# Two cross-attention stages on eight cores: first weights on a second DMA queue, context columns in halves, block four's key half split earlier

**Trace summary.** The page is one execution under the profiler, slowest core; times in us unless marked ns, Lnnn a source line. Parts: engine busy times, 40 slices in busy tenths (PEclk is TensorE's granted clock), DMA queues, the critical chain, the costliest instruction groups (busy, mean ns, idle before and its releaser), DMA issues.

```text
span 213.7 us, 5465 instructions; the slowest of 8 cores (212.9 to 213.7 us)
## 1 busy us (share of the span) xinstructions
PE 205.7 (96%) x1391; PEld 184.5 (86%) x1391; DVE 163.0 (76%) x384; ACT 143.1 (67%) x305; POOL 129.7 (61%) x199
## 2 busy tenths in 40 slices
PE   6999999999999999999999999999999999989994
PEld 5767778899899999999898688899998999979884
DVE  1399869889999696888836688899999968774442
ACT  3477378688888584877747556589888768664440
POOL 1019459769989575738921793358898767529100
PEclk9999999999999999999999999999999999999999
DMA  5993899884658634363300047845553071100000
GB/s 79 282 332 97 206 271 305 220 216 156 144 155 206 158 111 143 102 134 116 100 3 0 0 64 221 239 124 150 140 131 100 0 192 47 64 2 0 3 0 25
DMA packets 11756, 26.91 MB, mean 126 GB/s; under 512 B 1456, under 2 KB 6336, under 8 KB 11728
## 3 DMA queue, kind: packets, MB, share of 16 engines
q1 hardware_dynamic: 11728, 26.57, 46.2%
HBM read 26.42 MB, written 0.15 MB: 124 GB/s over the span
## 4 chain that ended last, share of the span: by engine, by line
PE 85%; DMA 6%; issue 2%; DVE 2%; ACT 2%; POOL 1%; SPq 0%; DVEq 0%; ACTq 0%; POOLq 0%
PE cmix_ps L1115 22%; PE scores_ps L985 16%; PE g_ps L985 8%; PE pT_ps L1090 7%; PE x_ps L1126 7%; PE q_bank L985 7%; PE pT_ps L985 5%; DMA raw_kq<-weights 4%; PE cmix_ps L985 2%; DMA raw_kq<-first_weights 2%; PE q_bank L1011 2%; PE pT_ps L1098 2%; PE q_bank L1204 2%; PE pT_ps L1327 1%; PE x_ps L985 1%
## 5 line engine op out<-in xcount | busy, mean ns | idle before, releaser
L369 POOL TENSOR_TENSOR w_kq_parts<-raw_kq,w_kq_parts 128x256 fp32r<-128x256 f32 x64 | 47.2, 769 | 19.6 <-ACT w_kq_parts L462 18.7
L369 POOL TENSOR_TENSOR w_vo_parts<-raw_vo,w_vo_parts 128x256 fp32r<-128x256 f32 x72 | 50.9, 738 | 11.1 <-ACT w_vo_parts L462 11.0
L1115 PE MATMUL cmix_ps<-probsT,c_parts 128*128 128x256 f32 x384 | 49.8, 285 | 0.4 <-ACT probsT L505 0.4
L1115 PEld LDWEIGHTS cmix_ps<-probsT,c_parts 128*128 128x128 f32 x384 | 47.5, 191 | 0.9 <-issue 0.6
L490 ACT ACTIVATE cT_raw<-scores_ps,softmax_stats 128x512 f32<-128x512 f32 x33 | 22.7, 690 | 8.6 <-DVE softmax_stats L731 7.7
L722 DVE TENSOR_REDUCE softmax_stats<-scores_ps 128x1 f32<-128x512 f32 x33 | 22.5, 682 | 2.8 <-PE scores_ps L985 2.7
L755 DVE TENSOR_TENSOR probsT<-pT_ps,probsT 128x512 fp32r<-128x512 f32 (+1 forms) x34 | 21.2, 665 | 2.1 <-ACT probsT L505 1.7
L505 ACT ACTIVATE probsT<-pT_ps 128x512 fp32r<-128x512 f32 (+1 forms) x34 | 18.0, 583 | 6.7 <-PE pT_ps L1090 6.3
L747 DVE TENSOR_SCALAR cT_raw<-cT_raw,softmax_stats 128x512 f32<-128x512 f32 x32 | 19.2, 635 | 1.7
L462 ACT ACTIVATE w_vo_parts<-raw_vo 128x1024 fp32r<-128x1024 f32 x18 | 18.9, 1057 | 0.0
L462 ACT ACTIVATE w_kq_parts<-raw_kq 128x1024 fp32r<-128x1024 f32 x17 | 18.1, 1062 | 1.2 <-PE q_bank L985 0.6
(11 more groups left out here) (173 smaller groups left out, 405.8 us busy)
## 6 DMA issues: line engine op xcount, KB each, us to landing
raw_vo<-weights SPq DMA_DIRECT2D x19, 512.0 KB, 5.4
raw_kq<-weights SPq DMA_DIRECT2D x18, 512.0 KB, 7.0
pair_rows_sb<-query_rows SPq DMA_DIRECT2D x16, 128.0 KB, 4.7
pair_rows_sb<-key_shift_rows SPq DMA_DIRECT2D x16, 128.0 KB, 5.8
raw_kq<-first_weights SPq DMA_DIRECT2D x2, 256.0 KB, 5.0
cT_raw<-cT SPq DMA_DIRECT2D x1, 512.0 KB, 7.2
c_raw<-c_rows SPq DMA_DIRECT2D x1, 512.0 KB, 9.7
pair_rows_sb<-up_bias_row SPq DMA_DIRECT2D x1, 512.0 KB, 6.2
```

The costliest lines, as they stand in the source:

```text
L369: ins = nc.gpsimd.tensor_tensor(wS[half][:, s, LO, at], raw[half][:, n % RAW_SLOTS, at], wS[half][:, s, HI, at].bitcast(F32), ALU.subtract)
L1115: ins = nc.tensor.matmul(cmix_ps[:, j], cS[:, s, c, j * P:(j + 1) * P], probsT[:, part, c], start=(c == 0 and (part, s) == (HI, LO)), stop ...
```

**Starting point.**

| | us |
|---|---|
| time before, median of 3 runs | 215.17 (214.76 to 215.34) |
| profiled execution, its own time | 215.3 |
| its span on the slowest core | 213.7 |
| TensorE (PE) busy | 205.7 (96% of the span) |
| VectorE (DVE) busy | 163.0 (76%) |
| ScalarE (ACT) busy | 143.1 (67%) |
| GpSimd (POOL) busy | 129.7 (61%) |

**Task.**

```python
def _L0_xattn_ref(h_english, h_lojban, w_q, w_k, w_v, w_o, alpha):
    q = einsum('blh,oh->blo', h_english, w_q)
    k = einsum('bsh,oh->bso', h_lojban, w_k)
    v = einsum('bsh,oh->bso', h_lojban, w_v)
    probs = softmax(einsum('blh,bsh->bls', q, k) / sqrt(256))
    return h_english + alpha * einsum('blo,po->blp', probs @ v, w_o)

def _cross_attention(q_in, kv_in, ...):      # H = 16 heads of K = 128
    kh = concatenate([kv_in @ wk + bk, bias_k]); vh = concatenate([kv_in @ wv + bv, bias_v])
    weights = softmax((q_in @ wq + bq) @ kh.T / sqrt(K))
    return (weights @ vh) @ wo + bo

def _forward(x, ctx, ...):
    x = x + _cross_attention(layer_norm(x), ctx, ...)      # layer 1
    x = x + _cross_attention(layer_norm(x), ctx, ...)      # layer 2
    return x + gelu(layer_norm(x) @ w_fc1 + b_fc1) @ w_fc2 + b_fc2
```

**Change tried.**

- The two first weights (`first_weights`) are loaded by ScalarE's own queue at its start, and no longer by SyncE's.
- The context columns `cT` are loaded in two halves, each with its semaphore; ScalarE copies each half when it has arrived, and the first scores start on the first half, with the passes in another order.
- ScalarE's split of block 4 stands ahead of `keys_hi(0, 3)`; VectorE's split of its key half stands ahead of the first query rows and `keys_lo(0, 3)`; GpSimd's split of the other half waits for VectorE's.
- `first_mix_sum` stands ahead of `keys_lo(0, 0)` on VectorE.

```diff
--- before.py
+++ after.py
@@ -227,7 +227,8 @@
 
 
         d_xT, d_wq, d_x, d_c, d_vecs, d_rows, d_up_bias, d_out = (sem(f"d_{s}") for s in ("xT", "wq", "x", "c", "vecs", "rows", "up_bias", "out"))
-        d_cT, d_key_rows, d_key_shift = sem("d_cT"), sem("d_key_rows"), sem("d_key_shift")
+        d_cT = [sem(f"d_cT{c}") for c in range(DC)]
+        d_key_rows, d_key_shift = sem("d_key_rows"), sem("d_key_shift")
         d_raw = [[sem(f"d_raw_{s}{i}") for i in range(RAW_SLOTS)] for s in ("kq", "vo")]
         d_pair_rows = [sem(f"d_pair_rows{i}") for i in range(ROW_SLOTS)]
 
@@ -307,9 +308,8 @@
 
             sp.dma_start(xT_raw[:], xT_dram).then_inc(d_xT, 16)
 
-            sp.dma_start(raw_first(WQ), first_dram[WQ]).then_inc(d_wq, 16)
-            sp.dma_start(raw_first(WK), first_dram[WK]).then_inc(d_raw[0][0], 16)
-            sp.dma_start(cT_raw[:], cT_dram).then_inc(d_cT, 16)
+            for c in range(DC):
+                sp.dma_start(cT_raw[:, c * T:(c + 1) * T], cT_dram[:, c * T:(c + 1) * T]).then_inc(d_cT[c], 16)
             load_half(0, 1)
             sp.dma_start(key_rows[:], key_row_dram).then_inc(d_key_rows, 16)
             load_half(1, 0)
@@ -404,6 +404,7 @@
                 ins = nc.gpsimd.tensor_tensor(vd[:, l], vecs[:, at + BIAS_V:at + BIAS_V + HEADS], vecs[:, at + BV:at + BV + HEADS], ALU.subtract)
             ins.then_inc(vd_ready, 1)
             ln_rstd(0)
+            pool.wait_ge(first_keys_lo, 4)
             split_lo(4, 0, LO_PIECES // 2)
             for l in range(LAYERS):
                 n0 = first_pair(l)
@@ -437,6 +438,8 @@
 
         @block.scalar
         def _(act):
+            act.dma_start(raw_first(WQ), first_dram[WQ]).then_inc(d_wq, 16)
+            act.dma_start(raw_first(WK), first_dram[WK]).then_inc(d_raw[0][0], 16)
             act.wait_ge(consts_ready, 1)
             nc.scalar.activation(warm[:], ones[:, 0:1], ACT.Exp)
 
@@ -552,8 +555,8 @@
             w0_hi(WQ)
             w0_hi(WK)
             queries_hi(0)
-            act.wait_ge(d_cT, 16)
             for c in range(DC):
+                act.wait_ge(d_cT[c], 16)
                 nc.scalar.activation(cT[:, HI, c], cT_raw[:, c * T:(c + 1) * T], ACT.Copy).then_inc(cT_hi, 1)
             g_parts_hi(0)
             act.wait_ge(d_raw[1][0], 16)
@@ -571,8 +574,8 @@
             keys_hi(0, 1)
             keys_hi(0, 2)
             normalized_hi(0)
+            split_hi(4, 0)
             keys_hi(0, 3)
-            split_hi(4, 0)
             keys_hi(0, 4)
             split_hi(5, 0)
             act.wait_ge(vd_ready, 1)
@@ -855,8 +858,8 @@
             dve.wait_ge(c_in_hi, 1)
             nc.vector.tensor_tensor(cS[:, LO, TC // 2:TC], c_rows[:, TC // 2:TC], cS[:, HI, TC // 2:TC].bitcast(F32), ALU.subtract).then_inc(c_in_lo_dve, 1)
             first_keys_parts_lo(2)
+            first_mix_sum()
             keys_lo(0, 0)
-            first_mix_sum()
             dve.wait_ge(d_vecs, 16)
             dve.wait_ge(exp_done, 1)
             link(nc.vector.reciprocal(rz0[:], z[:, 0, 0:1]))
@@ -870,13 +873,17 @@
 
             for l in range(LAYERS):
                 n0 = first_pair(l)
-                for k in ROW_KEYS[l]:
-                    keys_lo(l, k)
+                if l == 0:
+                    first_keys_parts_lo(4)
+                else:
+                    for k in ROW_KEYS[l]:
+                        keys_lo(l, k)
                 query_rows(n0)
+                if l == 0:
+                    for k in ROW_KEYS[l]:
+                        keys_lo(l, k)
                 for k in QUERY_KEYS[l]:
                     keys_lo(l, k)
-                if l == 0:
-                    first_keys_parts_lo(4)
                 queries_lo(n0)
                 for k in LATE_KEYS[l]:
                     keys_lo(l, k)
@@ -1061,8 +1068,6 @@
                         pe.wait_ge(exp_done, heads_before(n) - 1 + h if n > 1 else 1)
                         if i == 0:
                             wait_bank_keys(l, (S0, S1)[h])
-                    else:
-                        pe.wait_ge(cT_lo, DC)
                     if has_keys(n):
                         pe.wait_ge(k_lo, keys_before(l) + 2 * i + 2)
                         pe.wait_ge(q_hi, n + 1)
@@ -1070,8 +1075,19 @@
                                       late=0, lo_ready=lambda: pe.wait_ge(q_lo, n + 1))
                     else:
                         pe.wait_ge(g_hi, gs_through(n))
-                        ins = product(scores_ps[:, h], [(lambda s, j=j: gS[:, s, j, h], lambda s, j=j: cT[:, s, j]) for j in range(DC)],
-                                      late=0, lo_ready=lambda: pe.wait_ge(g_lo, gs_through(n)))
+                        if n:
+                            ins = product(scores_ps[:, h], [(lambda s, j=j: gS[:, s, j, h], lambda s, j=j: cT[:, s, j]) for j in range(DC)],
+                                          late=0, lo_ready=lambda: pe.wait_ge(g_lo, gs_through(n)))
+                        else:
+                            for part, context_parts in ((HI, (LO, HI)), (LO, (HI,))):
+                                if part == LO:
+                                    pe.wait_ge(g_lo, 1)
+                                for j in range(DC):
+                                    if part == HI:
+                                        pe.wait_ge(cT_lo, j + 1)
+                                    for s in context_parts:
+                                        ins = nc.tensor.matmul(scores_ps[:, h], gS[:, part, j, h], cT[:, s, j],
+                                                               start=(j == 0 and (part, s) == (HI, LO)), stop=(j == DC - 1 and part == LO))
                     ins.then_inc(s_done, 1)
 
             def transposes(n):
```

**Forecast.** TensorE follows a fixed order, so only its idle time in the first 32 us could be won. The start's -0.2 us and block four's +0.1 us sum to -0.1 us: 215.0 us, range 214.2 to 215.8.

**After the run.** Run time went up by 0.97%.

| | before | after |
|---|---|---|
| time, median of 4 runs | 215.12 us (214.76 to 215.34) | 217.45 us (217.09, 217.25, 217.65 and 237.22; without the last 217.25) |
| profiled execution, its own time | 215.3 us | 217.25 us |
| its span on the slowest core | 213.7 us | 215.7 us |
| spans of the eight cores | 212.9 to 213.7 us | 213.3 to 215.7 us |

The ratio of after to before is 1.0097, with a 95% interval of 1.0062 to 1.0133: slower, where no visible change had been forecast. Executions with a whole die at a lower clock (here the one of 237.22 us), and those over 1.5% above the fastest of their kernel, are left out of every ratio.

The account below looks back on a forecast made before the run.

Parts of the forecast that it names:

- The second queue and the halved context give about 0.2 us: At the start, ahead of the first queries: removing their 0.17 us lateness and perhaps another 0.1 us gives -0.2 us.
- The strongest way to slower: shared transfer engines, 216.0 us: At the start: first weights share engines with context halves, delaying first queries about 0.5 us; block four's rows add 0.4 us.
- Block four adds about 0.1 us: Before keys(0, 6): first rows' add and query transposes follow VectorE's split; part fits into the 0.52 us wait, rest adds 0.1 us.
- GpSimd's later start overlaps nothing that TensorE needs at once: At block four's split: GpSimd starting its half later was said to touch nothing TensorE needs at once; no time was assigned.
- The first mix gains 0.25 us, and it is no net gain: At first_out: moving the sum removes 0.25 us of a 0.38 us wait, but keys(0, 6) later waits 0.52 us for block four.
- what stands at the keys carries to the end: After keys(0, 6): TensorE is busy all 16.00 us from 32 to 48 us, so what is left there carries to the end.

**Why the prediction was wrong.**

**The main cause.** The changed kernel is 1% slower because the second of the two first weights lands late. In one queue this weight stood ahead of the context and of all later loads; in a queue of its own it shares the transfer engines with them. The weight was there at 8.1 to 9.2 us on the eight cores, before at 6.4 to 7.5 us. The product that needs it waited 1.0 to 2.3 us, and on two cores TensorE's granted clock then fell to 0.50 (1.2 GHz) for about 3.5 us, which cost 1.4 to 1.6 us more. Moving only the two loads to ScalarE's queue, with all else as before, made the kernel 1.5% slower (ratio 1.0153, 1.0099 to 1.0206); moving them back in the changed kernel gave 0.998 (0.9947 to 1.0012). With SyncE's loads held back until both weights had landed, the second one was there by 6.6 us on every core, out of the same second queue. So the sharing is shown, not only argued. One queue does not end the falls of the clock, it makes them rarer: with the two weights back in one queue a core's clock fell in 5 of 10 executions, and in the kernel before in 6 of 21, while in the changed kernel at least one core's fell in all four. How far the falls in the kernel before come from the same weight is not shown.

The Trainium skill, "DMA: Bandwidth & Descriptors", section "Issuing engines are not separate DMA queues", says that loads started by different engines run on the same 16 DMA engines and interleave, and its section "Queues, rings and completion order" that each of these takes turns between the queues that have work. The trace agrees: from 5 to 7 us the slowest core moved 0.15 MB from ScalarE's queue and 0.12 MB from SyncE's. One queue had moved 0.49 MB in that stretch, but from 1 to 7 us both kernels moved nearly the same, 0.79 and 0.83 MB. So the start as a whole was not slower; of what was moved, the two weights of 0.52 MB got only 0.42 MB.

**"The second queue and the halved context give about 0.2 us."** This step failed. It asked only whether the *first* weight would come earlier, found that the fill matmuls cap that gain, and took the queue as harmless. (Its two terms, 0.17 and 0.1 us, also add to 0.27 us.) The first weight did come early enough: ScalarE split it at 5.05 us at the latest on the eight cores, at 6.07 us before, and no first query waited. The second weight had little slack on the slowest core before: there by 7.54 us, its last part by 8.97 us, the product at 9.50 us. It came 1.7 us later. How long TensorE then waits depends on where its earlier work ends as well: with the weight at 9.23 and 9.08 us two cores waited 2.31 and 1.39 us, as their start fills had taken 4.28 and 5.03 us.

**"The strongest way to slower: shared transfer engines, 216.0 us."** The mechanism was named, with the wrong victim (the first weight) and too small a size (0.5 us of delay). What it left out was the clock. With eight more fill matmuls in the changed kernel, which kept TensorE at work while the weight was still late, every core kept its clock and the ratio was 1.001 (0.9978 to 1.0042) instead of 1.0097. On the slowest core the fall was worth 1.6 us: from the product that folds the queries to the keys of block four it is 21.80 us in the changed kernel and 20.22 us with more fill, although the weight had come 0.48 us later there. The Trainium skill, "TensorE: Matmul & The Clock Gate", section "Part 1: The HAM clock gate (the "warmup" mystery)", says that TensorE's clock has a throttled level of 1.2 GHz and that activity releases 2.4 GHz. The trace agrees in the two levels, with a granted clock of 0.50 from 13 to 15 us and 1.00 from 16 us on, while TensorE was at work.

**"Block four adds about 0.1 us."** Wrong in sign. With this order alone the kernel took 0.9968 of the time before (0.994 to 0.9995). The estimate came from the slowest core, where the block landed late. On the seven others of that execution it had landed in time, and only the order held it back. From the first transposes to the keys of block four, TensorE needed 14.37 to 14.73 us before; with this order alone it needed 13.76 to 13.83 us on the six cores where ScalarE did not wait for the block, and 14.31 and 14.73 us on the two where it did. So the order gains about 0.7 us where the block is there, and little or nothing where it is late. The serial cost that was forecast does exist, as a wait of 0.51 us on a core where the block landed late.

Part of that gain is a step that the prediction took for empty: "GpSimd's later start overlaps nothing that TensorE needs at once". Where GpSimd had started its half first, VectorE's half took 1.15 to 1.21 us; with GpSimd held back it takes 0.69 us, and the keys wait for it.

**"The first mix gains 0.25 us, and it is no net gain."** By the traces it is a loss. The sum moved ahead, but the low part of the mix now stands behind the split of keys(0, 0). TensorE waits 0.20 us and then 0.39 us there, 0.59 us instead of 0.38 us. In the changed kernel the stretch from the first transposes to the keys of block four takes 14.24 to 14.30 us on all eight cores, 0.4 to 0.5 us more than with the new order of block four alone. Of the rest of the change, only the moved sum reorders work in this stretch, but no run has it alone, so this is read from traces and not tested. It gives back more than half of what block four's order had gained.

**The time by steps, on the slowest cores.** All differences are those of the starts of TensorE's work.

| step | before | after | change |
|---|---|---|---|
| the product that folds the queries starts | 9.50 us | 10.90 us | +1.40 us, the late weight |
| from there to the first transposes | 6.20 us | 7.55 us | +1.35 us, the clock 1.6 us, less waiting behind it -0.2 us |
| from there to the keys of block four | 14.54 us | 14.25 us | -0.29 us, block four -0.7 us, the first mix +0.4 us |
| the keys of block four start | 30.24 us | 32.70 us | +2.46 us |

At the end 2.0 us are left (spans 215.7 and 213.7 us). That what stands at the keys carries to the end holds within some tenths: from them to the end it is 183.2 to 183.5 us on the eight cores before and 183.0 to 183.3 us on seven after. Core 0 of after, with 184.1 us, had one more wait of 0.76 us. The cores that kept their clock ended at 213.3 to 214.9 us, against 212.9 to 213.7 us before.

**What to carry to other kernels.**

In these runs a single queue worked as a priority list: the weights that stood first in it were there first. Before a load is moved to a second queue, look at what then runs beside it, and ask of *each* load on the path how much slack it has, not only of the first one. In a kernel that fills idle time to keep TensorE's clock, price a new wait with the fall of the clock, on the slowest of all cores: here the clock cost 1.4 to 1.6 us on top of a product that started 1.4 us late. And when one of several reorderings shows no effect, look at its own stretch: here one gained 0.7 us and another seems to have given 0.4 us of it back.

**What the runs showed of the hardware that was not expected.**

A wait of the same length does not always lower the clock. It fell after 0.92 us on one core (weights in one queue) and after 1.6 us on another (the changed kernel), while a third core of the same execution kept it after 1.6 us. In the kernel with only the queue moved, it fell after 2.1 us and more, and not after 1.6 us; with SyncE's loads held back, one core stood still for 2.83 us and kept 1.00. What decides is open.

VectorE's and GpSimd's subtractions can slow each other, and it mattered which started first. Where GpSimd started about 0.1 us ahead, they took 1.15 to 1.21 us (VectorE) and 1.87 us (GpSimd, two of them); where VectorE started 0.05 us ahead, it took 0.69 us, as it does alone, and GpSimd 1.93 us. Alone, GpSimd's two take 1.45 us.
